# Attention scores computed twice, keys on the partitions the second time, and GpSimd given two of eight products

## What was changed

- The score pair of two heads for all 256 queries fills both buffers of psS, and serves the maximum alone: one reduction of 128x1024 every second step, nearly two batches ahead (`LEAD`).
- The maxima are split into two bf16 parts, transposed on TensorE, copied by ScalarE and sent by DMA into two further rows of the query operand; the key operand has ones there.
- `shifted` makes the scores again with keys on the partitions and the maximum already taken off, 98 rows deep. ScalarE takes the exponential of 128x512 in place in PSUM. The transposes of the exponentials and of the adjacency are gone; the adjacency comes transposed from the host, and ScalarE adds 1e-06 to it in SBUF.
- VectorE makes six products of a batch. For heads 1 and 6 the exponential goes to SBUF and GpSimd makes the product.
- One of GpSimd's three subtractions for the parts becomes a copy on ScalarE. The biases bo and bg and the running expert counts are added by TensorE, through a matrix whose first row is ones; the two layer norms share one chain of small operations on GpSimd.
- x is loaded straight into its resident place, five batches ahead; the small weights come transposed from the host; the expert weights are loaded during the last eight batches. The loop body is unrolled over four batches instead of two.

```diff
@@ -35,6 +35,12 @@
 PRODUCTS = (3, 2, 1)
+MAX_PARTS = 2
+LEAD = 14
+POOL_HEADS = (1, 6)
+REPEATS = 0
 DMA = 16
...
@@ -404,46 +427,58 @@
...
+                if has(b, 3, NB):
+                    h, q = use(i, par, 3)
+                    n1, q1 = use4(i, par, 1)
+                    ge_apart(sp, s_parts, b + 4)
+                    if has(b, 1, NB):
+                        ge(sp, s_pack[q1], DMA * 2 * len(PRODUCTS) * (n1 + 1))
                     sp.dma_start(parts_dram[q].rearrange("s p t -> p s t"), parts[:, q, :, :]).then_inc(s_store[q], DMA)
+                if has(b, 1, NB):
+                    _, q = use4(i, par, 1)
+                    ge_apart(sp, s_nt, b + 2)
+                    for k in range(MR):
+                        sp.dma_start(qp[KS + k:KS + k + 1, q], nT[k * HEADS:(k + 1) * HEADS, :]).then_inc(s_nm[q], DMA)
+                if has(b, 3, NB):
+                    h, q = use(i, par, 3)
+                    _, q4 = use4(i, par, 3)
                     ge_apart(sp, s_store[q], DMA * (h + 1))
...
@@ -528,7 +565,34 @@
...
+            def product(b, i, par, m):
+                _, q = use(i, par, 0)
+                k = POOL_HEADS.index(m)
+                ge_apart(pool, s_adj, b + 1)
+                ge_apart(pool, s_av, 2 * b - 2 + m // HG + 1)
+                ge_apart(pool, s_exp, b * GR + m + 1)
+                g.tensor_tensor(pT[:, m, :], adj_in[:, q, :], exs[:, k, :], ALU.mult).then_inc(s_mulp, 1)
...
             def body(b, i, par):
+                if has(b, 3, NB):
+                    pool.wait_ge(s_qk, b + 4)
+                    ge(pool, s_p1, b + 3)
+                    g.tensor_tensor(halves(rest), halves(qk), part_of(use(i, par, 3)[1], 0),
+                                    ALU.subtract).then_inc(s_rest, 1)
+                if has(b, 0, NB):
+                    product(b, i, par, POOL_HEADS[0])
+                if has(b, 3, NB):
+                    _, q = use(i, par, 3)
+                    pool.wait_ge(s_p1, b + 4)
+                    g.tensor_tensor(part_of(q, 2), halves(rest), part_of(q, 1), ALU.subtract).then_inc(s_parts, 1)
...
@@ -536,44 +600,31 @@
                     index = rows[:, q, :, :, D].bitcast(I32)
                     link(g.tensor_scalar(index, index, float(2 * N), None, ALU.add))
                     ge_apart(pool, s_pos, b - 2)
-                    for c in range(NC):
...
-                if isinstance(b, int) and b == -1:
+                    scatters(q, 0)
...
-                    h, q = use(i, par, 2)
-                    pool.wait_ge(s_qk, b + 3)
-                    link.count(g.tensor_tensor(halves(rest), halves(qk), part_of(q, 0), ALU.subtract))
...
@@ -605,61 +656,64 @@
             def exps(b, m, G):
-                act.wait_ge(s_max, G + 1)
-                ge(act, s_t, G - 1)
-                for j in range(2):
-                    ins = s.activation(ex[:, m % 2, j * N:(j + 1) * N], psS[:, m % 2, j * N:(j + 1) * N],
-                                       ACT.Exp, bias=nmax[:, m % 4, j:j + 1])
+                act.wait_ge(s_st, G + 1)
+                if m in POOL_HEADS:
+                    k = POOL_HEADS.index(m)
+                    ge(act, s_mulp, (b - 1) * len(POOL_HEADS) + k + 1)
+                    ins = s.activation(exs[:, k, :], psT[:, m % 2, :], ACT.Exp)
+                else:
+                    ins = s.activation(psT[:, m % 2, :], psT[:, m % 2, :], ACT.Exp)
                 ins.then_inc(s_exp, 1)
...
+                    if m == 1 and has(b, 3, NB):
+                        _, q = use(i, par, 3)
+                        act.wait_ge(s_rest, b + 4)
+                        s.activation(part_of(q, 1), halves(rest), ACT.Copy).then_inc(s_p1, 1)
...
+                    if m == 3 and has(b, 1, NB):
+                        act.wait_ge(s_ntp, b + 2)
+                        s.activation(nT[:, :], psQ[0:MR * HEADS, 0:N], ACT.Copy).then_inc(s_nt, 1)
...
@@ -667,24 +721,30 @@
                                                bias=top[:, c, 1:2], scale=-1.0)
                         ins.then_inc(s_gexp, 1)
                     if m == 6 and has(b, 1, NB):
-                        _, q = use(i, par, 1)
-                        act.wait_ge(s_ap, b + 2)
-                        ge(act, s_mul, GR * b)
-                        s.activation(adjT[:, q, :, :], psQ[:, :].rearrange("p (c k) -> p c k", c=NC),
-                                     ACT.Identity, bias=adj_eps[:, 0:1]).then_inc(s_a, 1)
+                        h, q = use(i, par, 1)
+                        ge_apart(act, s_adjin[q], DMA * (h + 1))
+                        s.activation(adj_in[:, q, :], adj_in[:, q, :], ACT.Identity,
+                                     bias=adj_eps[:, 0:1]).then_inc(s_adj, 1)
...
@@ -723,129 +783,128 @@
...
             def body(b, i, par):
...
-                    if m + 2 < GR and has(b, 0, NB) or m + 2 >= GR and has(b, 1, NB):
-                        dve.wait_ge(s_s, G + 3)
-                        v.tensor_reduce(nmax[:, (m + 2) % 4, :], psS[:, m % 2, :].rearrange("p (j k) -> p j k", j=2),
+                    off, head = (m + LEAD) // GR, (m + LEAD) % GR
+                    if m % 2 == 0 and has(b, off, NB):
+                        _, q = use(i, par, off)
+                        dve.wait_ge(s_s, (b + off) * (GR // 2) + head // 2 + 1)
+                        v.tensor_reduce(nmax[:, q, head:head + 2, :], psS[:, :, :].rearrange("p h (c k) -> p h c k", c=NC),
                                         AX.X, ALU.max, negate=True).then_inc(s_max, 1)
...
+                    if m == 1 and has(b, 1, NB):
+                        _, q = use(i, par, 1)
+                        dve.wait_ge(s_max, (b + 2) * (GR // 2))
+                        ge(dve, s_ntp, b + 1)
+                        link.count(v.tensor_copy(npart[:, :, 0:HEADS], nmax[:, q, :, :].rearrange("p h c -> p c h")))
...
+                    if has(b, 0, NB) and m not in POOL_HEADS:
+                        _, q = use(i, par, 0)
                         if m == 0:
-                            dve.wait_ge(s_a, b + 1)
-                        dve.wait_ge(s_t, G + 1)
-                        ge(dve, s_av, G - 3 if m % 2 else G - 2)
-                        v.tensor_tensor(pT[:, m % 4, :].rearrange("p (j c q) -> p j c q", j=2, c=NC),
-                                        psT[:, m % 2, :].rearrange("p (j c q) -> p j c q", j=2, c=NC),
-                                        adjT[:, par, :, qc * P:(qc + 1) * P].unsqueeze(1)
-                                        .broadcast_to([P, 2, NC, P]), ALU.mult).then_inc(s_mul, 1)
+                            dve.wait_ge(s_adj, b + 1)
+                        ge(dve, s_av, 2 * b - 2 + m // HG + 1)
+                        dve.wait_ge(s_exp, G + 1)
+                        v.tensor_tensor(pT[:, m, :], psT[:, m % 2, :], adj_in[:, q, :], ALU.mult).then_inc(s_mul, 1)
...
+                    if m == 1 and has(b, 1, NB):
+                        _, q = use(i, par, 1)
+                        link.after()
+                        v.tensor_tensor(npart[:, :, HEADS:2 * HEADS], nmax[:, q, :, :].rearrange("p h c -> p c h"),
+                                        npart[:, :, 0:HEADS], ALU.subtract).then_inc(s_np, 1)
...
@@ -912,150 +971,160 @@
...
             def scores(b, i, par, off, m, G):
-                h, q = use(i, par, off)
+                n, q = use4(i, par, off)
...
-                    pe.wait_ge(s_pack[q], DMA * 2 * len(PRODUCTS) * (h + 1))
-                ge(pe, s_exp, G - 1)
-                qc, h0 = group_of(m)
-                for j in range(2):
-                    ins = t_.matmul(psS[:, m % 2, j * N:(j + 1) * N], qp[:, q, h0 + j, qc * P:(qc + 1) * P],
-                                    kp[:, q, h0 + j, :], start=True, stop=True)
+                    pe.wait_ge(s_pack[q], DMA * 2 * len(PRODUCTS) * (n + 1))
+                ge(pe, s_max, (b + off) * (GR // 2) + m // 2)
+                for _ in range(1 + REPEATS):
+                    for j in range(2):
+                        for c in range(NC):
+                            ins = t_.matmul(psS[:, j, c * N:(c + 1) * N], qp[0:KS, q, m + j, c * P:(c + 1) * P],
+                                            kp[0:KS, q, m + j, :], start=True, stop=True)
                 ins.then_inc(s_s, 1)
-            def transposes(b, m):
-                G = b * GR + m
-                pe.wait_ge(s_exp, G + 1)
-                ge(pe, s_mul, G - 1)
-                for k in range(4):
-                    ins = t_.transpose(psT[:, m % 2, k * P:(k + 1) * P], ex[:, m % 2, k * P:(k + 1) * P], ident[:, :])
-                ins.then_inc(s_t, 1)
...
-            def values(b, q, g, G):
-                if g == 0:
+            def shifted(b, i, par, off, m, G):
+                n, q = use4(i, par, off)
+                if m == 0:
+                    pe.wait_ge(s_nm[q], DMA * MR * (n + 1))
+                m2 = (m - 2) % GR
+                if m2 in POOL_HEADS:
+                    ge(pe, s_exp, G - 1)
+                else:
```

(188 more changed lines are left out.)

364 lines of the change are left out of this document (150 added, 214 removed).

## The program it belongs to

```python
h = layernorm(x)
q, k, v = split_heads(h @ Wq.T), split_heads(h @ Wk.T), split_heads(h @ Wv.T)
scores = einsum('bhqd,bhkd->bhqk', q, k) / sqrt(16) + log(adj + 1e-06)
x = x + (softmax(scores) @ v).merge_heads() @ Wo.T + bo
h = layernorm(x)
top2 = top_k(h @ Wg.T + bg, 2)             # weights: softmax of the two
x = x + sum over the two experts e of weight_e * (relu(h @ W1[e].T + b1[e]) @ W2[e].T + b2[e])
```

## Where the time went without the edit

| what | measured |
|---|---|
| time, median of three runs | 809.41 us (809.39 to 810.09) |
| profiled execution, its own time and span | 807.96 us, 806.2 us |
| busy, share of the span | PE 88%, PEld 77%, DVE 74%, ACT 73%, POOL 71% |
| chain that ended last | PE 57%, DVE 13%, issue 12%, DMA 6%, ACT 5%, POOL 3% |
| maxima L750, exponentials L611, products L785 | 174.8, 214.5 and 173.3 us busy |
| transposes L939, scores L930, values L954 (PE) | 155.8, 99.7 and 82.9 us busy |

### Profiler output for the unedited kernel

How to read it: one execution, slowest core, us unless ns; L and a number is a source line. 1 busy time by engine, 2 the same in 40 slices (tenths; PEclk the granted TensorE clock), 3 DMA queues, 4 the chain that set the end, 5 groups by cost and what they waited for, 6 DMA issues and landing times.

```text
span 806.2 us, 29397 instructions
## 1 busy us (share of the span) xinstructions
PE 708.1 (88%) x7313; PEld 619.1 (77%) x7314; DVE 594.3 (74%) x1915; ACT 592.4 (73%) x1571; POOL 569.4 (71%) x707
## 2 busy tenths in 40 slices
PE   3599989989899899898998996399999999999994
PEld 1477777777777777777777774299999999999993
DVE  1478998989989999899998995366666555565552
ACT  3468888888888888888888884277777777677762
POOL 5635777877778777777787745376878778778685
PEclk9989999999999999999999997599999999999997
DMA  2956746455464564544645551244445444444453
GB/s 69 209 146 159 207 119 161 113 141 153 117 151 123 135 159 114 144 133 122 170 102 151 162 152 41 70 58 68 66 61 70 64 64 68 63 68 65 62 69 30
DMA packets 109764, 88.68 MB, mean 110 GB/s; under 512 B 12440, under 2 KB 99104, under 8 KB 109728
## 3 DMA queue, kind: packets, MB, share of 16 engines
q1 hardware_dynamic: 85056, 68.95, 33.0%
q0 software_dynamic: 24096, 19.03, 17.0%
q10 hardware_dynamic: 576, 0.27, 0.1%
HBM read 51.87 MB, written 36.32 MB: 109 GB/s over the span
## 4 chain that ended last, share of the span: by engine, by line
PE 57%; DVE 13%; issue 12%; DMA 6%; ACT 5%; POOL 3%; DVEq 2%; POOLq 1%; SPq 1%; ACTq 0%
PE psO L954 8%; PE psS L1086 7%; PE psT L1086 6%; PE psR L1098 6%; PE psQ L1098 6%; PE psT L939 5%; DVE pT L785 5%; PE psQ L985 4%; PE psS L930 4%; DMA out<-yw,xr 4%; ACT ex L611 3%; PE psR L992 2%; DVE onehot L820 2%; PE psR L1021 2%; PE psR L1012 2%
## 5 line engine op out<-in xcount | busy, mean ns | idle before, releaser
L591 POOL DMA_INDIRECT out<-yw,xr x136 | 211.7, 1557 | 76.7 <-DVE yw L904 39.6
L611 ACT ACTIVATE ex<-psS,nmax 128x256 f32<-128x256 f32 x512 | 214.5, 471 | 63.2 <-DVE nmax L750 52.7
L750 DVE TENSOR_REDUCE nmax<-psS 128x2 f32<-128x512 f32 x256 | 174.8, 683 | 53.3 <-PE psS L930 53.0
L542 POOL DMA_INDIRECT routed_rows<-rows,posi x128 | 127.1, 993 | 74.7 <-DVE posi L793 42.8
L785 DVE TENSOR_TENSOR pT<-psT,adjT 128x512 f32<-128x512 f32 x256 | 173.3, 677 | 0.6 <-PE psT L939 0.6
L939 PE MATMUL psT<-ident,ex 128*128 128x128 f32 x1024 | 155.8, 274 | 0.0
L892 DVE TENSOR_SCALAR hT<-psT,b1T 128x128 f32<-128x128 f32 x272 | 82.9, 346 | 97.0 <-PE psT L1086 96.2
L939 PEld LDWEIGHTS psT<-ident,ex 128*128 128x128 f32 x1024 | 121.4, 142 | 3.7
L930 PE MATMUL psS<-kp,qp 96*128 96x256 bf16 x512 | 99.7, 276 | 13.1 <-DMA kp<-qk_parts 11.7
L702 ACT ACTIVATE hT<-psS,b1T 128x128 f32<-128x128 f32 x272 | 83.7, 358 | 14.6 <-issue 12.2
L954 PE MATMUL psO<-pT,vaug 128*32 128x128 f32 x2048 | 82.9, 280 | 11.5 <-DVE pT L785 11.5
(11 more groups left out here) (139 smaller groups left out, 1209.3 us busy)
## 6 DMA issues: line engine op xcount, KB each, us to landing
qk_parts<-parts SPq DMA_DIRECT2D x32, 384.0 KB, 2.7
xr<-routed_rows SPq DMA_DIRECT2D x136, 65.0 KB, 1.9
adj_in<-in_adj SPq DMA_DIRECT2D x32, 256.0 KB, 3.4
qp<-qk_parts SPq DMA_DIRECT2D x32, 192.0 KB
kp<-qk_parts SPq DMA_DIRECT2D x32, 192.0 KB
xin<-in_x SPq DMA_DIRECT2D x32, 128.0 KB, 3.2
qp<-qk_parts SPq DMA_DIRECT2D x32, 128.0 KB
kp<-qk_parts SPq DMA_DIRECT2D x32, 128.0 KB
```

The lines of the kernel that those rows point to most:

```text
L542: g.indirect_dma_start(xs, bass.IndirectOffsetOnAxis(ap=posi[:, q, k:k + 1], axis=0), rows[:, q, c, s, :], None).then_inc(s_sc[q], DMA)
L591: g.indirect_dma_start(out, bass.IndirectOffsetOnAxis(ap=xr[:, v, D:D + 1].bitcast(U32), axis=0), yw[:, v, :], None, compute_op=ALU.add).t ...
L611: ins = s.activation(ex[:, m % 2, j * N:(j + 1) * N], psS[:, m % 2, j * N:(j + 1) * N], ACT.Exp, bias=nmax[:, m % 4, j:j + 1])
L750: v.tensor_reduce(nmax[:, (m + 2) % 4, :], psS[:, m % 2, :].rearrange("p (j k) -> p j k", j=2), AX.X, ALU.max, negate=True).then_inc(s_max, 1)
```

## Measured

Run time went up by 22.5%.

The changed kernel takes 994.31 us (median of 4 runs, 981.72 to 995.62) against 809.4 us before: ratio 1.2247, 95% interval 1.2147 to 1.2347. It is slower by 185 us; the forecast was 779 us.

The account below looks back on a forecast made before the run. TensorE (90.7 of 100 us busy) and VectorE (91.1) were taken to share the attention stage's bound. A batch falling to about 13.4 us saves 1.1 us over 31 batches, 34 us, less some 4 us for the start: 779 us, between 752 and 804.

Parts of the forecast that it names:

- about 0.5 us less on TensorE: Attention batch: TensorE loses 4.0 us of transposes and gains second score, bias and count matmuls, about 0.5 us less in all.
- 1 us less on ScalarE: Attention batch: ScalarE has half as many exponentials of double width against two added copies, about 1 us less.
- GpSimd the least busy: Attention batch: GpSimd gains two products of about 1.16 us, loses one subtraction and small operations, and stays the least busy.
- TensorE's 1.3 us of idle time in a batch should shrink by about half: Attention batch: TensorE's idle time about halves, as maxima are made long ahead and transposes no longer wait for an exponential.
- the 13.4 us a batch that I forecast: Attention stage: a batch was expected to take about 13.4 us, against 14.51 us before.
- VectorE 1.8 us less: Attention batch: VectorE loses two products of 0.676 us, some maxima time and small operations, so no longer shares the bound.
- 4 us for the deeper start: Start of the attention pipeline: being deeper, it takes back some 4 us of the 34 us gained over 31 batches.
- The rival that I named: Maxima's DMA queued behind SyncE's 384 KB store delays each batch's first head; 15 us a batch; chance of slower 0.13.
- the side I gave 0.13: Whole kernel: the outcome slower, at chance 0.13, against 0.84 for faster and 0.03 for no change.
- the 828 us that I put there: Whole kernel: the time if the maxima's DMA delays the first head and a batch takes 15 us.

## Looking back

### Why the prediction was wrong

The main cause is the order of TensorE's instructions. The change issues the second scores of head m+2 at step m, into a PSUM buffer that VectorE's product m must first free (ScalarE's exponential, for the two heads that GpSimd multiplies), and TensorE's transposes, projections and routing of step m stand behind that wait. Before, TensorE's step m waited for product m-1 at even steps and for product m-2 at odd ones, so TensorE could be one to two steps ahead of VectorE. Now whatever delays a product delays TensorE's small work, which ScalarE, VectorE and GpSimd then wait for. TensorE's weight loads waited 74.8 us of 200 us for a product, against 11.2 before; with the scores issued one step later and nothing else changed, they waited 9.8 us and the kernel took 891.7 instead of 994.3 us. From the first to the last residual (the sum that ends a batch's attention), a batch took 14.22 us before, 19.28 in the changed kernel and 16.11 with the one step: 98 of the 157 us that the batches lost. In batches that ran wholly at the granted clock 1.00 the three are 14.5, 17.9 and 15.5 us.

The Trainium skill's page "PSUM — Partial Sum Buffer", section Engine vs sequencer instructions, says that the queues of ScalarE, VectorE and GpSimd are strictly first in, first out and that matmuls start in program order. The trace agrees: transposes whose input was ready at 328.41 us started at 330.27, right behind the scores that had waited 2.23 us for a product.

- **The work per engine.** I forecast about 0.5 us less on TensorE, 1 us less on ScalarE and GpSimd the least busy. In a batch at the full clock TensorE was busy for 11.88 us (13.2 before), ScalarE for 11.20 (12.4) and GpSimd for 10.63 (10.9). These terms had the right sign and were about right or too small, and they decided nothing, because no engine was the bound any longer.
- **Failed: "TensorE's 1.3 us of idle time in a batch should shrink by about half".** That step took idle time as a share that falls with the work. I noted that the maxima are made long ahead and the transposes no longer wait for an exponential, and didn't ask what the new scores wait for and what stands behind them. The idle time grew to 6.1 us in a batch of 18.0 us, by the wait for the product. Of the 5.9 us between the 13.4 us a batch that I forecast and the 19.28 measured, the scores one step later gave back 3.2.
- **Failed: VectorE 1.8 us less.** It was busy for 13.27 us in that batch, as before. Two operations with both inputs in SBUF, of 128x2 and 128x16 elements, took 1.12 and 1.22 us there, each ending with the GpSimd operation beside it (326.99 and 326.98 us; 328.25 and 328.22 us), while the shortest of their kind took 0.16 and 0.17 us. Without these 2.0 us VectorE would have been at 11.3 us, near the forecast. With the scores one step later the two took 0.16 and 0.17 us again, and VectorE was busy for 11.29 us. So the gain of that step holds the end of this hold-up as well. The hold-up alone is the smaller part: with the second part of the maxima left out, both operations were out of GpSimd's way (one is gone, the other took 0.16 us), TensorE's wait for the product stayed at 67.4 us, a batch at the granted clock 1.00 took 16.6 us and the kernel 958.0 us, 36 us less.
- **Mis-sized: 4 us for the deeper start.** The first residual came 26.8 us later; which part of the change makes that wasn't tested.
- **The rival that I named was not it.** It had the first head of every batch wait for the maxima's load by DMA, queued behind a 384 KB store. No wait in the trace names that load. The time came out on the side I gave 0.13, by another mechanism, and beyond the 828 us that I put there.

The Trainium skill's page "SBUF — State Buffer", section Who interferes with whom, says that a VectorE instruction with two SBUF inputs contends with a GpSimd instruction that reads SBUF, and that the port pair they share is an exclusive lock. The trace agrees, by the four ends above; the products on VectorE, which read one input from PSUM, stayed at 0.675 us.

The lower clock (0.897 over the launch, 0.971 before) adds to the loss but doesn't make it. Four batches ran wholly at the granted clock 1.00 and took 17.9 us each, 3.4 us above the batch before. The average was 19.28 us, so about 1.4 us of the 5.06 us that a batch lost lie in the batches at a lower clock, those at the loop's end among them: an estimate, from these averages. Score matmuls made twice, to give TensorE more work, left the clock at 0.88 (0.89 without) from 200 to 500 us and cost 11 us. Layer-norm statistics moved behind the last product of a batch, which cut VectorE's longest wait from 39.3 to 26.6 us of 200, changed nothing (996.7 us).

What stays open: the best variant, the scores one step later and ScalarE's new copy moved behind the normalised rows, took 877.1 us, 68 us above before. 21 us of that are the start, and the batches are 1.54 us longer on average. A batch of it at the granted clock 1.00 took 14.75 us, 0.24 us above before, so little of the circle is left there; the rest lies in batches at a lower clock (16.23 us at 0.89) and in the four at the end of the loop body (19.1 to 21.2 us). Why the clock fell in those batches stays open. Moving the scores a second step later made the kernel slower again (1090.5 us), with ScalarE waiting for them, so the order is right within one step only. Fewer products on GpSimd, a second PSUM buffer more, and the one part of the maxima together with the new order weren't tried.

### What to carry to other kernels

When a stage is moved ahead in a pipeline of in-order engines, write down for each step which product its first wait names, before and after: here one step in the place of that wait was worth 3.2 us a batch, more than the 1.3 us of work taken off TensorE. Small work on an engine inherits every wait issued ahead of it, so a matmul that waits for another engine belongs as late as its consumer allows, and not later: in this kernel one step too early cost 103 us, one step too late 199 us. Busy sums bound a pipeline from below; they forecast it only where the same engine stays full.

### What had not been expected

- A VectorE operation of 128x2 elements with two SBUF inputs took up to 1.12 us beside a GpSimd operation of 1.16 us, seven times its own 0.16 us. One step in TensorE's order was enough to part the two.
- At the end of the loop body, now unrolled over four batches, VectorE stood for 2.78 us with nothing in the profile to wait for (four such gaps, four batches or 78 us apart, 10.9 us in all from 60 to 660 us); with the body of two batches the list of waits has none on VectorE.

```profile
362.72 1.23 DVE L805 TENSOR_REDUCE nmax<-psS 128x4 f32<-128x1024 f32 x1 [2.78 <-issue]
```

- GpSimd's product of 128x512 took 1.27 us where its subtraction of the same size took 1.15 us.
- From 200 to 300 us TensorE was busy for 68 us at a granted clock of 0.90, and for 91 us at 1.00 before. With the score matmuls made twice it was busy for 223 us of 200 to 500 us, against 206 without, and the clock was 0.88 against 0.89.
